# Slot numbers beside the scores, half of a group's scatters one turn earlier, one bias moved into the experts', an offset at another mark

## The diff under test

- `slots(c)` on VectorE stands behind the first `add_shared`, ahead of `shift_batches`, in all turns, and the matmuls of `sum_counts` behind those of the scores. It also takes the logits of the two choices (`picked_lg`, `values`) and keeps `picked` and `slot` of all groups.
- With the slot numbers there earlier, four of a group's eight scatters are made while it is c, and the other four in the next turn.
- `bias_x` is gone. `bias_experts` adds bs2 once to b2 of the eight experts, in turn 17; each row takes its experts' results with weights that add up to 1.
- `offset_x` of group t + 1 is made in turn t when the product z is full, and no longer at the start of turn t + 1.
- `place_rows` works on both choices in one instruction and uses the kept `picked`, and goes into turn 17 between `place_tiles` and the second `add_shared`; the logits' difference stands ahead of it, and the weights behind the loop.

```diff
@@ def filled()
                 if a is not None:
                     yield ("s", a)
+                if c is not None:
+                    yield ("sums", c)
                 if c == G - 1:
-                    yield from (("sums", c), ("totals", 0))
+                    yield ("totals", 0)
...
-                if c is not None and c < G - 1:
-                    yield ("sums", c)
@@ block.gpsimd
-            def bias_x(g):
-                pool.wait_ge(x_added, 2 * (g + 1))
-                x_g = X[:, GT * g:GT * (g + 1), :]
-                pool.tensor_tensor(x_g, x_g, bs2[:].unsqueeze(1).to_broadcast([P, GT, D]), ALU.add).then_inc(x_biased, 1)
...
+            offset_x(0)
             for t in range(TURNS):
                 a, b, c, d = groups_of(t)
-                if a is not None:
-                    offset_x(a)
-                if d is not None and d > 0:
-                    bias_x(d - 1)
                 if d is not None and d < G - 1:
-                    scatter(d, 0, 1)
+                    scatter(d, GT, GT + 1)
                     if a is not None:
-                        let_pass("s", a)
-                    scatter(d, 1, 2)
+                        let_pass("down", d, 0)
+                    scatter(d, GT + 1, GT + 2)
                     if a is not None:
                         let_pass("down", d, 1)
-                    scatter(d, 2, 3)
-                    if a is not None:
-                        let_pass("z", b)
-                    scatter(d, 3, 4)
+                    scatter(d, GT + 2, 2 * GT)
+                if c is not None:
+                    scatter(c, 0, 1)
+                if a is not None and b is not None:
+                    let_pass("z", b)
+                if t + 1 < G:
+                    offset_x(t + 1)
+                if c is not None:
+                    scatter(c, 1, 2)
                 if b is not None:
                     root2(b)
-                if d is not None and d < G - 1:
-                    scatter(d, 4, 5)
...
+                if c is not None:
+                    scatter(c, 2, 3)
                     if a is not None:
                         let_pass("up", c, SC - 1)
-                    scatter(d, 6, 7)
+                    scatter(c, 3, GT)
+                if c == G - 1:
+                    scatter(c, GT, 2 * GT)
...
-            scatter(G - 1, 0, 2 * GT)
-            bias_x(G - 1)
@@ def slots(g)
-                step(dve.tensor_tensor(picked[:], rank, choices[:], ALU.is_equal))
-                step(dve.tensor_tensor(picked[:], picked[:],
+                step(dve.tensor_tensor(picked[:, :, ks, :], rank, choices[:], ALU.is_equal))
+                dve.tensor_tensor(picked_lg[:], picked[:, :, ks, :], LG[:, ks, :].unsqueeze(1).to_broadcast([P, 2, GT, E]), ALU.mult)
+                step(dve.tensor_tensor(picked_run[:], picked[:, :, ks, :],
                                        running[:].rearrange("p e t -> p t e").unsqueeze(1).to_broadcast([P, 2, GT, E]), ALU.mult))
-                step(dve.tensor_reduce(slot[:], picked[:], AX.X, ALU.add))
+                dve.tensor_reduce(values[:, :, ks], picked_lg[:], AX.X, ALU.add)
+                step(dve.tensor_reduce(slot[:, :, ks], picked_run[:], AX.X, ALU.add))
@@ def place_rows()
-                for choice, value in enumerate((v1, v2)):
...
+                step(dve.tensor_tensor(move, pick, moved[:].unsqueeze(1).to_broadcast([P, 2 * NT, E]), ALU.mult))
+                step(dve.tensor_reduce(y_move[:].rearrange("p c t -> p (c t)"), move, AX.X, ALU.add))
+                step(dve.tensor_tensor(y_row[:], slot[:], y_move[:], ALU.add))
                 step(dve.tensor_copy(y_row_of[:], y_row[:]))
...
+            def bias_experts():
...
+                dve.wait_ge(experts_loaded, 16 * EXPERT_LOADS)
+                b2 = w1_all[:, :, HC * P + HC:]
+                step(dve.tensor_tensor(b2, b2, bs2[:].unsqueeze(1).to_broadcast([P, E, D]), ALU.add))
@@ block.vector, the loop
+                if c == G - 1:
+                    bias_experts()
...
+                if c is not None:
+                    slots(c)
                 if c == G - 1:
-                    slots(c)
                     place_tiles()
+                    compare_choices()
+                    place_rows()
...
-                if c is not None and c < G - 1:
-                    slots(c)
...
-            place_rows()
+            weigh_choices()
```

More of the change, by code:

```diff
@@ L142, in phase_a @@
         region_start, base = m.sb("region_start", [P, E]), m.sb("base", [P, E])
[L143 to L148, removed]
+        choices, picked_run, picked_lg = (m.sb(n, [P, 2, GT, E]) for n in ("choices", "picked_run", "picked_lg"))
+        picked, picked_move = m.sb("picked", [P, 2, NT, E]), m.sb("picked_move", [P, 2, NT, E])
+        slot, values, y_row, y_move = (m.sb(n, [P, 2, NT]) for n in ("slot", "values", "y_row", "y_move"))
+        moved = m.sb("moved", [P, E])
+        diff, ratio, den = (m.sb(n, [P, NT]) for n in ("diff", "ratio", "den"))
         limits, more = m.sb("limits", [P, MAX_TILES]), m.sb("more", [P, E, MAX_TILES])
@@ L171, in phase_a @@
         W_LOADS = 11
+        w1_all, w2_all = experts
+        HC = T["L0_ffn_w1"].shape[2] // P
+        EXPERT_LOADS = 3 + E
         x_dram, q_dram = rows(T["x"]), rows(T["ctx_1024"])
@@ L279, in _ @@
             sp.wait_ge(tails_filled, 16 * E)
-            sp.wait_ge(experts_loaded, 16 * (3 + E))
+            sp.wait_ge(experts_loaded, 16 * EXPERT_LOADS)
             sp.wait_ge(cleared, 16 * (sorted_x.shape[0] // SLOTS - E * REGION))
@@ L565, in place_rows, with compare_choices, weigh_choices @@
                 step(dve.tensor_tensor(moved[:], moved[:], region_row[:], ALU.subtract))
[L566 to L574 removed]
+                pick = picked[:].rearrange("p c t e -> p (c t) e")
+                move = picked_move[:].rearrange("p c t e -> p (c t) e")
+                step(dve.tensor_tensor(move, pick, moved[:].unsqueeze(1).to_broadcast([P, 2 * NT, E]), ALU.mult))
+                step(dve.tensor_reduce(y_move[:].rearrange("p c t -> p (c t)"), move, AX.X, ALU.add))
+                step(dve.tensor_tensor(y_row[:], slot[:], y_move[:], ALU.add))
                 step(dve.tensor_copy(y_row_of[:], y_row[:]))
[L576 removed]
+            def compare_choices():
+                dve.tensor_tensor(diff[:], values[:, 1, :], values[:, 0, :], ALU.subtract).then_inc(diff_ready, 1)
+            def weigh_choices():
                 dve.wait_ge(ratio_ready, 1)
@@ L833, in _ @@
                     make_scores(a)
+                if c is not None:
+                    sum_counts(c)
                 if c == G - 1:
-                    sum_counts(c)
                     sum_totals()
```

23 lines of the change are left out of this document (5 added, 18 removed).

## What the kernel has to compute

```python
x = x + xattn_0(layernorm(x), ctx)           # z = [c, a@q, c*(a@q), c*q2c] @ W_l.T + b_l
...
logits = xf @ gate_w + gate_b
top_w, top_i = jax.lax.top_k(logits, 2)
gw = jax.nn.softmax(top_w, axis=-1)
...
    h = gelu(xf @ w1[e] + b1[e])
    out = out + combine[:, e:e + 1] * (h @ w2[e] + b2[e])
shared = gelu(xf @ ws1 + bs1) @ ws2 + bs2
x = x + out + shared
...
x = x + xattn_1(layernorm(x), ctx)
x = x + ffn_1(layernorm(x))
```

## Baseline

| | us |
|---|---|
| median of three runs | 1438.0 (1437.44 to 1439.12) |
| the profiled execution | 1438.58 |
| its span, first to last instruction | 1436.9 |
| first stage, to the first load of the second | 380.8 |
| TensorE busy in the span | 1303.9 (91%) |
| VectorE busy | 1021.4 (71%) |
| GpSimd busy | 550.8 (38%) |

### Its profile

How to read it: one execution, slowest core, us unless ns; L and a number is a source line. 1 busy time by engine, 2 the same in 40 slices (tenths; PEclk the granted TensorE clock), 3 DMA queues, 4 the chain that set the end, 5 groups by cost and what they waited for, 6 DMA issues and landing times.

```text
span 1436.9 us, 41847 instructions
## 1 busy us (share of the span) xinstructions
PE 1303.9 (91%) x16184; PEld 1144.7 (80%) x16185; DVE 1021.4 (71%) x2395; ACT 776.6 (54%) x1480; POOL 550.8 (38%) x576
## 2 busy tenths in 40 slices
PE   4898898889499999975899999999999999999976
PEld 4777777777399999974678888888888888888876
DVE  3688888887565555532687878787787878787674
ACT  3454454453255555533666666666666666656642
POOL 2156655665412222227434344443435344331000
PEclk9899999999799999997999999999999999999999
DMA  3111111530422222222111101111011100110000
GB/s 84 31 47 48 56 57 40 162 83 32 125 71 77 76 77 77 76 58 68 27 26 31 31 15 30 35 28 27 21 32 33 30 20 26 34 27 14 2 10 16
DMA packets 90348, 66.85 MB, mean 47 GB/s; under 512 B 24816, under 2 KB 81136, under 8 KB 90192
## 3 DMA queue, kind: packets, MB, share of 16 engines
q1 hardware_dynamic: 78592, 38.51, 9.5%
q0 software_dynamic: 11600, 26.10, 6.1%
HBM read 40.73 MB, written 23.86 MB: 45 GB/s over the span
## 4 chain that ended last, share of the span: by engine, by line
PE 48%; POOL 2%; DVE 2%; issue 1%; ACT 1%; DMA 0%; DVEq 0%; POOLq 0%; ACTq 0%
PE c_ps_w L83 21%; PE c_ps_w L1408 8%; PE c_ps_s L1374 5%; PE c_ps_w L1397 5%; PE c_ps_w L1425 4%; PE c_ps_w L1383 3%; PE c_ps_w L1327 2%; POOL c_back L1256 1%; DVE c_shifted L1705 0%; DVE c_shifted L1702 0%; DVE c_r_max L1704 0%; POOL k_X L1266 0%; DMA c_back<-sorted_y,k_y_row_of 0%; POOL c_back L1265 0%; ACT c_o_t L1557 0%
## 5 line engine op out<-in xcount | busy, mean ns | idle before, releaser
L1277 POOL TENSOR_TENSOR c_rstd<-c_var,c_minus_half 128x1 f32<-128x1 f32 x64 | 35.8, 560 | 441.6 <-DVE c_var L1685 441.6
L91 POOL DMA_INDIRECT sorted_x<-f_XN,f_slot_of x128 | 127.8, 998 | 86.3 <-PE a_ps_w L773 52.5
L1256 POOL DMA_INDIRECT c_back<-sorted_y,k_y_row_of x128 | 136.2, 1064 | 38.9 <-issue 34.4
L1408 PEld LDWEIGHTS c_ps_w<-c_wo,c_o_t 128*128 128x128 f32 x1024 | 123.9, 195 | 23.6 <-ACT c_o_t L1557 20.3
L1408 PE MATMUL c_ps_w<-c_wo,c_o_t 128*128 128x128 f32 x1024 | 128.8, 280 | 14.0 <-ACT c_o_t L1557 10.5
L1049 PE MATMUL d_ps_y<-e_w_all,d_h_t 128*128 x1136 | 139.4, 277 | 0.0
L1049 PEld LDWEIGHTS d_ps_y<-e_w_all,d_h_t 128*128 128x128 f32 x1136 | 134.2, 194 | 0.0
L934 POOL DMA_DIRECT2D sorted_y<-d_y_rows x71 | 52.7, 742 | 208.6 <-DVE d_y_rows L965 204.3
L1529 ACT ACTIVATE c_q_t<-c_ps_w 128x512 f32<-128x512 f32 x128 | 74.6, 601 | 93.0 <-PE c_ps_w L83 91.7
L1003 ACT ACTIVATE d_h_t<-d_ps_h,d_biases 128x256 f32<-128x256 f32 x284 | 111.8, 475 | 5.3 <-PE d_ps_h L83 5.1
L1702 DVE TENSOR_TENSOR c_shifted<-c_ps_s,c_mask 128x1024 f32<-128x1024 f32 x64 | 78.4, 1225 | 49.4 <-PE c_ps_s L1374 48.2
(11 more groups left out here) (240 smaller groups left out, 3648.0 us busy)
## 6 DMA issues: line engine op xcount, KB each, us to landing
d_x_rows<-sorted_x SPq DMA_DIRECT2D x71, 128.0 KB, 2.1
sorted_y<-d_y_rows POOLq DMA_DIRECT2D x71, 128.0 KB, 2.2
k_X<-in_x SPq DMA_DIRECT2D x16, 256.0 KB
a_q_rows<-in_ctx SPq DMA_DIRECT2D x16, 256.0 KB
c_ctx_rows<-in_ctx SPq DMA_DIRECT2D x16, 256.0 KB, 2.9
out<-k_X SPq DMA_DIRECT2D x16, 256.0 KB, 2.4
sorted_x<-f_XN,f_slot_of POOLq DMA_INDIRECT x128
e_w_all<-in_L_ffn_w SPq DMA_DIRECT2D x1, 2048.0 KB
```

The lines of the kernel that those rows point to most:

```text
L91: pool.indirect_dma_start(out=sorted_x, out_offset=bass.IndirectOffsetOnAxis(ap=slot_of[:, choice, t:t + 1], axis=0), in_=XN2[:, t, :], in ...
L1256: pool.indirect_dma_start(out=back[:, choice, k, :], out_offset=None, in_=sorted_y, in_offset=bass.IndirectOffsetOnAxis(ap=y_row_of[:, cho ...
L1408: last = pe.matmul(w[:, 0:D], o_t[:, j, :], wo[:, j, :], start=(j == 0), stop=(j == J - 1))
```

## Expected

GpSimd's two adds were taken to hold up VectorE's ranks, making TensorE wait 2.10 us a turn. Terms -26.2 - 1.3 - 1.6 + 2.0 - 12.0 = -39.1 us from 1438.58 gave 1399.5, range 1393 to 1410.

## On the chip

The edit saved 2.8% of the run time.

The kernel now takes 1396.86 us (median of eight runs, 1394.94 to 1397.6) against 1437.07 (median of eight, 1434.7 to 1439.12): a ratio of 0.972, with a 95% interval from 0.971 to 0.973. The forecast was 1399.5, in a range of 1393 to 1410.

The account below looks back on a forecast made before the run.

Parts of the forecast that it names:

- the cause: First stage's full turns: GpSimd's offset_x and bias_x hold VectorE's add up 2.82 us; 2.10 comes out on TensorE.
- the new mark: offset_x, started when the turn's output product is full, stalls VectorE between nothing and 1.28 us a turn; taken as nothing.
- Rival A: Offset still catches VectorE, or the root comes late behind a scatter: about 1407 us; chance with rival B 0.18.
- 18.28 is a turn in which TensorE is the bound.: Turn 3, without bias_x, was read as TensorE-bound at 18.28 us; each full turn was to go there.
- turns 4 to 14: The eleven full turns with a bias: 227.32 us to 201.1, -26.2, of which 4.5 from three slow-clock turns.
- turn 2: Turn 2 has offset_x alone, one stall of some 1.3 us: -1.3.
- turn 16: No attention there, so 1.6 us of new TensorE idle at the counts' sums and 0.4 at normalise2: +2.0.
- rival B: Three turns stay slow-clocked, or turn 16's idle sets that off: 1.5 us each, 1401 to 1406; chance with rival A 0.18.
- VectorE ends at 367.3 and not 379.29: -12.0: End of the first stage: VectorE finishing earlier shortens it by 12.0 us, between -9 and -12.5.
- about one more for the data: End of the stage: GpSimd's last eight scatters end at 365.2, about 1 us more for data, under VectorE's 367.3.
- the counts' sums have cover: In full turns TensorE waits only 0.1 to 0.2 us, for the hand-over, at the counts' matmul.
- Rival C: sum_counts lacks cover, so ranks' delays come out on TensorE in full: about 1450 us, slower; chance 0.03.

Follow-up runs that it names:

- e1_bias: Kernel before, with only bias_x taken off GpSimd and bs2 added once to the experts' biases: 1418.87 us, ratio 0.986.
- e9_offset_alone: Kernel before, with only offset_x moved behind the product z, the bias still added at the turn's start: 1419.97 us, ratio 0.987.
- e10_both_there: Changed kernel with the bias added on GpSimd again, right behind the offset at its new place: 1404.02 us, ratio 0.977.
- e7_dve: Changed kernel with six fills of an unread tile on VectorE behind the last turn, ahead of the weights: 1396.93 us, ratio 0.971.
- e2_offset: Changed kernel with offset_x put back to the start of its own group's turn: 1415.73 us, ratio 0.985.
- e5_whole: Changed kernel with all eight scatters of a group made in the turn after, the split undone: 1400.26 us, ratio 0.974.
- e7_pool: Changed kernel with six fills of an unread tile on GpSimd between the last group's first and last four scatters: 1399.26 us, ratio 0.973.
- e3_slots: Changed kernel with slot numbers and their sums back at their old places in all turns but the last: 1399.39 us, ratio 0.973.
- e8_memset: Kernel before, with each bias_x add on GpSimd replaced by a 128x512 memset of an unread tile: 1418.69 us, ratio 0.986.

## Review

### Why the forecast was near, and where it missed

That the sum came near is in part luck. In the profile turns 2 to 15 gave 7.5 more than their terms, the end 1.5 less, and all else 1.4 less: -43.7 for -39.1. The medians lie 40.2 apart, closer to the forecast, in part because this profile escaped a slow clock in turn 16 and some of it in turn 2 (below).

**Held: the cause.** GpSimd's two adds beside the ranks were the bound's cause; with both away from there the maxima's wait is gone, and each part alone gives half (e1_bias, e9_offset_alone).

**Held: the new mark.** I had to choose between nothing and 1.28 a turn, and took nothing. It is nothing, for one add and for two (e10_both_there). The ranks do not lie 18 us from the mark, as I wrote: in the changed kernel they end some 6 before the offset and begin 8.5 behind it. Rival A's first half falls. Its second half, a root that comes late in GpSimd's queue, is real: it needs one add more.

**Missed: "18.28 is a turn in which TensorE is the bound."** A full turn is 17.78, and over turns 4 to 14 that is 11 x 0.5 = 5.5, the whole of the 5.4 by which the term was too small. Turn 3 of before, which I took for a test without a price, had a hold and a wait of its own. The offset, from 70.45 to 71.86, stands beside another of the ranks' instructions, the comparison of line 515, and holds it for 1.07 over its 0.42:

```profile
70.65 1.49 DVE L515 TENSOR_TENSOR a_ties<-f_LG 128x256 f32<-128x256 f32 x1
```

With only the offset elsewhere, turn 3 is 17.73 (e9_offset_alone). TensorE in turn 3 of the kernel before:

```profile
73.26 2.05 PE L814 MATMUL a_ps_w<-a_ws,a_h_t 128*128 128x128 f32 x16
75.49 0.27 PE L742 MATMUL a_ps_w<-k_ident,a_s_max 128*4 128x128 f32 x1 [0.18 <-DVE a_s_max L590]
75.74 0.46 PE L773 MATMUL a_ps_w<-a_wl_t,a_c_t 128*128 128x128 f32 x2
```

From the start of down's half to that of the product it takes 75.74 - 73.26 = 2.48. The same two steps without a wait, in turn 3 after, are 73.60 - 71.62 = 1.98:

```profile
71.62 2.03 PE L821 MATMUL a_ps_w<-a_ws,a_h_t 128*128 128x128 f32 x16
73.49 0.27 PE L749 MATMUL a_ps_w<-k_ident,a_s_max 128*4 128x128 f32 x1
73.60 0.39 PE L780 MATMUL a_ps_w<-a_wl_t,a_c_t 128*128 128x128 f32 x2
```

So a wait that shows as 0.18 costs 0.50: the rows of TensorE overlap where it runs on (each begins before the one ahead has ended), and a wait ends that overlap on both sides of the short transpose. This is also why TensorE's busy time fell from 18.06 to 17.74 with the same 143 matmuls. I had read the busy 18.07 as work.

**Missed: turn 2**, -2.4 for -1.3. Turn 2 is at a low clock before and after (0.75 and 0.80), and differs between executions of the same program: in e7_dve, whose code up to the last turn is the changed kernel's, it took 19.52 (0.74).

**Held in the mechanism, near by luck in the size: turn 16.** +2.25 for +2.0, with 1.46 of idle at the sums for 1.6. But rival B's second part, that the slow clock follows this idle, came true in most executions: of the six profiled kernels with this idle of 1.45 to 1.47, four then take 18.1 to 18.3 at 0.89 to 0.91 (e2_offset, e5_whole, e7_dve, e7_pool), which is +3.9 and more; only the changed kernel's is at 1.00 throughout. The five without that idle (before, e1_bias, e3_slots, e8_memset, e9_offset_alone) take 14.2 to 14.5 at 1.00. In e7_dve the matmul pairs behind the idle take 0.63. Turns 2 and 16, 1.5 and 1.6 longer there than in the changed kernel's profile, with the 0.6 at the end, are what parts its span of 1396.6 from 1393.2.

**Missed: who sets the end.** "VectorE ends at 367.3 and not 379.29: -12.0" was right for VectorE (-11.9), but the stage waits for GpSimd's last scatter and 3.73 beyond, and had done so before, with 0.29 to spare. I had put GpSimd's eight scatters "under that" (and 355.1 + 9.8 is 364.9, not 365.2; 8 x 1.27 would be 10.2). From the first slot instruction to the end of the last scatter I had 365.2 - 353.55 = 11.65; it is 332.52 - 319.98 = 12.54, of which 322.43 - 321.65 = 0.78 lies between slot numbers and first scatter, a term I had left out. And "about one more for the data" stood for what is 3.73. GpSimd's own end moved by 27.31 - 16.77 = 10.54, and so did the stage's.

**Held: the counts' sums have cover.** Rival C, a slower kernel, needed a delay of 2.5 a turn on VectorE; there is none, and the sums don't wait in a full turn at all. Two runs show its mechanism at a smaller size: 0.47 of wait at the sums is 0.50 a turn in e10_both_there, and 0.86 is 0.89 in e2_offset, where two full turns fell to the slow clock besides.

### What to carry to other kernels

A VectorE instruction with two operands in SBUF should not stand beside a GpSimd add that reads SBUF. Move one of them to where VectorE reads PSUM or takes statistics; a single operand alone is no safe sign, as the tensor_scalar at the end was held (2.01 and 3.05). Look at the rows there, and check what is queued behind it on GpSimd. Take a floor for a turn only from one in which the bounding engine shows no wait at all: a wait of 0.2 in the middle of short matmuls can hide half a us. At a barrier, measure the distance from each engine's last instruction to the next stage's first one in two kernels: the one whose distance stays the same is the one to suspect, and a delay put on it settles it.

### What was not expected of the hardware

GpSimd's 114th scatter, the second of group 14, begins 3.1 us late, with nothing shown that it waits for (3.08 in the changed kernel). In all twelve kernels the 114th begins 3.1 us behind the end of the 113th, whatever stands beside it: with whole groups (3.09, in the last turn), with late slots (3.10), and in e10_both_there with an add between them. Count and group can't be told apart, as the order of the scatters is the same in all. Why was not tried.

```profile
309.72 0.96 POOL L91 DMA_INDIRECT sorted_x<-f_XN,f_slot_of  x1 [3.08 <-issue]
```

A held VectorE instruction can begin before the GpSimd add does: in e9_offset_alone the sum of the ranks began 0.45 ahead of the bias, was held all the same, and ended 0.29 behind it. In e8_memset it is 0.45 and 0.29 with the offset.
